# Cross-attention and experts: routing inside the batch bodies, fixed stretches per expert, and outputs summed by the expert blocks

### What is the reference?

```python
x = x + xattn(layernorm(x), ctx)          # x: 8 x 112 x 512, 16 heads, 375 keys in two parts
xn = layernorm(x)
gate = softmax(xn @ Wg + bg)              # 8 experts
topv, topi = top_k(gate, 2)
h = gelu(xn @ W1[e] + b1[e])              # 512 -> 1024
h = gelu(h @ W2[e] + b2[e])               # 1024 -> 1024
eo = h @ W3[e] + b3[e]                    # 1024 -> 512
x = x + sum over the two experts of topv * eo     # per token, 896 tokens
```

### Which lines change?

Each batch's routing (weights, top-2, rank among the tokens so far, slots) runs two bodies later, between the heads. `slots_d` has a fixed stretch of 1152 rows per expert, which starts as a running count `sofar`, so a slot is known as soon as the batch's own ranks are. A row is now 528 numbers: the 512 normalised values, the token's number and its eight gate weights. Only the first 256 rows of each stretch are pre-filled with rows that carry an out-of-range token number; sixteen indirect DMAs fill the 256 rows behind each expert's last row (never within the first 256) after the counts are known. `x1` with the residual is stored in `out` itself. Each expert block gathers its rows' sums so far from `out`, VectorE weighs its output and adds, and two indirect DMAs scatter the sums back; the final gathers, additions and stores go. Block j + 1's rows are read after the fills have landed, and GpSimd goes on to block j + 1 when the sums of block j have landed.

```diff
+REGION = 9 * P
+ROW = 528
+FAR = 4096
+FILLS = BLOCK // P
-        slots_d = nc.dram_tensor("slots_d", ((MAX_BLOCKS + 1) * BLOCK, D), F32).ap()
-        xn2_d = nc.dram_tensor("xn2_d", (B, L, D), F32).ap()
-        x1_d = nc.dram_tensor("x1_d", (B, L, D), F32).ap()
+        slots_d = nc.dram_tensor("slots_d", (E * REGION, ROW), F32).ap()
+        rows_out = out.rearrange("b l d -> (b l) d")
+        rows = sb("rows", [P, 2, ROW])
+        has_route = lambda b: b > FIRST + 1
# sync, body -1
-                    for r in range(0, ROWS, B):
-                        n = min(B, ROWS - r)
-                        sp.dma_start(by_partition[:, r:r + n, :], xr[:, :].unsqueeze(1).to_broadcast([P, n, D])).then_inc(S["zero_stored"], 16)
+                    for e in range(E):
+                        sp.dma_start(slots_d[e * REGION:e * REGION + BLOCK, :].rearrange("(p r) d -> p r d", p=P),
+                                     rows[:, 1, :].unsqueeze(1).to_broadcast([P, FILLS, ROW])).then_inc(S["zero_stored"], 16)
# sync, each tail
-                    sp.dma_start(x1_d[b - 1], x1[0:L, :]).then_inc(S["x1_stored"], 16)
-                    (xn2_d stored per batch, read back in the last body)
+                    sp.dma_start(out[b - 1], x1[0:L, :]).then_inc(S["x1_stored"], 16)
# sync, expert loop
-            sp.wait_ge(S["scattered"], 16 * 2 * B)
+            sp.wait_ge(scattered[0], 32 * (B // 2))
+            sp.wait_ge(scattered[1], 32 * (B // 2))
             sp.dma_start(xs, slots_d[0:BLOCK, :].rearrange("(t p) d -> p t d", p=P)).then_inc(S["xs_in"], 16)
...
+                    row = sp.value_load(rowi[0:1, bass.ds(j + 1, 1)], min_val=0, max_val=E * REGION - BLOCK)
+                    sp.wait_ge(S["filled"], 16 * FILLS * E)
                     sp.wait_ge(S["xT_ready"], j + 1)
-                    sp.dma_start(xs, slots_d[bass.ds((j + 1) * BLOCK, BLOCK), :].rearrange("(t p) d -> p t d", p=P)).then_inc(S["xs_in"], 16)
+                    sp.wait_ge(S["share_set"], 2 * j + 2)
+                    sp.dma_start(xs, slots_d[bass.ds(row, BLOCK), :].rearrange("(t p) d -> p t d", p=P)).then_inc(S["xs_in"], 16)
...
-                            sp.dma_start(slots_d[bass.ds(j * BLOCK, BLOCK), :].rearrange("(t p) d -> p t d", p=P), ys).then_inc(S["y_out"], 16)
...
-                    sp.wait_ge(S["y_out"], 16 * (j + 1))
+                    sp.wait_ge(S["added"], 32 * (j + 1))
...
-            for b in range(B):
-                sp.dma_start(rows_x[b][0:L, :], x1_d[b]).then_inc(S["x1_in"], 16)
-            for b in range(B):
-                sp.wait_ge(S["fin_b"], b + 1)
-                sp.dma_start(out[b], rows_x[b][0:L, :]).then_inc(S["out_done"], 16)
# gpsimd
+            def add_block(j):
+                e = pool.value_load(ebi[0:1, j:j + 1], min_val=0, max_val=E - 1)
+                pool.wait_ge(S["xs_in"], 16 * (j + 1))
+                pool.tensor_copy(tok[:, :], xs[:, :, D].bitcast(U32)).then_inc(S["share_set"], 1)
+                pool.tensor_copy(share[:, :], xs[:, :, bass.ds(e + (D + 1), 1)].rearrange("p t a -> p (t a)")).then_inc(S["share_set"], 1)
+                pool.wait_ge(S["share_set"], 2 * j + 2)
+                for t in range(2):
+                    pool.indirect_dma_start(
+                        out=sofar_out[:, t, :], out_offset=None, in_=rows_out,
+                        in_offset=bass.IndirectOffsetOnAxis(ap=tok[:, t:t + 1], axis=0),
+                        bounds_check=T - 1, oob_is_err=False).then_inc(S["gathered"], 16)
+                for t in range(2):
+                    pool.wait_ge(S["row_done"], 2 * j + t + 1)
+                    pool.indirect_dma_start(
+                        out=rows_out, out_offset=bass.IndirectOffsetOnAxis(ap=tok[:, t:t + 1], axis=0),
+                        in_=ys[:, t, :], in_offset=None, bounds_check=T - 1, oob_is_err=False).then_inc(S["added"], 16)
+                pool.wait_ge(S["added"], 32 * (j + 1))
+            def scatter(r):
+                pool.wait_ge(S["slotu_done"], r + 1)
+                for c in range(2):
+                    pool.indirect_dma_start(
+                        out=slots_d, out_offset=bass.IndirectOffsetOnAxis(ap=slotu[0:L, r % 2, c:c + 1], axis=0),
+                        in_=rows[0:L, r % 2, :], in_offset=None).then_inc(scattered[r % 2], 16)
+                    if h == 4 and has_route(b):
+                        scatter(b - 2)
+            scatter(LAST)
+            pool.wait_ge(S["fill_ready"], 1)
+            for t in range(FILLS):
+                for e in range(E):
+                    pool.indirect_dma_start(
+                        out=slots_d, out_offset=bass.IndirectOffsetOnAxis(ap=fillu[:, t, e:e + 1], axis=0),
+                        in_=rows[:, 0, :], in_offset=None).then_inc(S["filled"], 16)
# vector, in the bodies (batch r = b - 2): weights at head 1, choice at 2, slots at 3
+                    if h == 1 and has_route(b):
+                        gate_weights(b - 2)
+                    if h == 2 and has_route(b):
+                        gate_choice(b - 2)
+                    if h == 3 and has_route(b):
+                        gate_slots(b - 2)
+            def gate_slots(r):
+                dve.wait_ge(S["rank_ready"], r + 1)
+                dve.tensor_tensor(pick[0:L], bc(pvb[0:L, 0:E].unsqueeze(1), [L, 2, E]), sel[0:L], ALU.mult).then_inc(S["rank_read"], 1)
+                dve.tensor_tensor(sofar[0:L, :], sofar[0:L, :], msk[0:L, :], ALU.add).then_inc(S["g_sofar"], 1)
+                dve.wait_ge(S["rank_read"], r + 1)
+                dve.tensor_reduce(slotf[0:L, :], pick[0:L], AX.X, ALU.add).then_inc(S["slot_sum"], 1)
+                dve.wait_ge(S["slot_sum"], r + 1)
+                dve.tensor_copy(slotu[0:L, r % 2, :], slotf[0:L, :]).then_inc(S["slotu_done"], 1)
# vector, expert loop
+                            dve.wait_ge(S["gathered"], 32 * (j + 1))
+                            dve.wait_ge(S["y_sb"], j + 1)
+                            for t in range(2):
+                                dve.scalar_tensor_tensor(ys[:, t, :], ys[:, t, :], share[:, t:t + 1], sofar_out[:, t, :],
+                                                         ALU.mult, ALU.add).then_inc(S["row_done"], 1)
# tensor, at head 3
+            def rank(r):
+                pe.wait_ge(S["g_mask"], r + 1)
+                if r:
+                    pe.wait_ge(S["g_sofar"], r)
+                pe.matmul(pvb[0:L, 0:E], upper[0:L, 0:L], msk[0:L, :], start=True, stop=False)
+                pe.matmul(pvb[0:L, 0:E], ones[0:L, 0:L], sofar[0:L, :], start=False, stop=True).then_inc(S["rank_ready"], 1)
```

More of the change, by code:

```diff
@@ L133, in cross_attention_moe @@
         xl2 = sb("xl2", [P, 2, NC, B], F32R)
-        vlast = x1[0:B, :]
+        vlast = rows[0:B, 0, 0:D]
         off = [0]
@@ L173, in cross_attention_moe @@
                    halves[:, i, NC * IMGE:].rearrange("p (c k) -> p c k", c=NC)) for i in range(2))
[L176 to L181, removed]
@@ L190, in cross_attention_moe @@
-        slotu = sb("slotu", [P, 2, B], U32)
-        topw = sb("topw", [P, 2, B])
-        ebi = sb("ebi", [1, 16], I32)
+        lg, ex, top, msk, sofar = (sb(n, [P, E]) for n in ("lg", "ex", "top", "msk", "sofar"))
+        lmax, gsum, grec, far = (sb(n, [P, 1]) for n in ("lmax", "gsum", "grec", "far"))
+        ids = sb("ids", [P, B])
+        tif, slotf = sb("tif", [P, 2]), sb("slotf", [P, 2])
+        sel, pick = sb("sel", [P, 2, E]), sb("pick", [P, 2, E])
+        topi = sb("topi", [P, E], U32)
@@ new lines, in cross_attention_moe @@
+        slotu = sb("slotu", [P, 2, 2], U32)
+        fillu = sb("fillu", [P, FILLS, E], U32)
+        tok, share = sb("tok", [P, 2], U32), sb("share", [P, 2])
+        ebi, rowi = sb("ebi", [1, 16], I32), sb("rowi", [1, 16], I32)
+        weights_of = lambda p: rows[0:L, p, D + 1:D + 1 + E]
+        notbelow = scr[:, 0:64].rearrange("p (a b) -> p a b", a=E)
+        upto = scr[:, 64:128].rearrange("p (a b) -> p a b", a=E)
+        steps_at = scr[:, 128:128 + E * FULL].rearrange("p (a b) -> p a b", a=E)
@@ new lines, in cross_attention_moe @@
+        begun = scr[:, 160:160 + E * FULL].rearrange("p (a b) -> p a b", a=E)
+        nblk, ends = scr[:, 192:200], scr[:, 200:208]
+        fillm, places = scr[:, 208:216], scr[:, 216:216 + FILLS]
+        fillf = scr[:, 224:224 + FILLS * E].rearrange("p (t e) -> p t e", t=FILLS)
+        cmpb = scr[:, 256:256 + 16 * E].rearrange("p (j e) -> p j e", e=E)
+        before = scr[:, 384:384 + 16 * E].rearrange("p (j e) -> p j e", e=E)
+        ebf, begins, rowf, blocks = (scr[:, 512 + 16 * i:528 + 16 * i] for i in range(4))
@@ L196, in cross_attention_moe @@
         off[0] = even_at
         raw = [part(PIECE) for _ in range(4)]
-        back = scr[:, off[0]:off[0] + 6 * D].rearrange("p (b d) -> p b d", b=6)
-        rows_n = [back[:, i, :] for i in range(6)] + [xb, x1]
-        xs = part(2 * D).rearrange("p (t d) -> p t d", t=2)
+        xs = part(2 * ROW).rearrange("p (t d) -> p t d", t=2)
```

(159 more changed lines are left out.)

67 lines of the change are left out of this document (17 added, 50 removed).

### Where does the old version spend its time?

One profiled execution on the slowest core, in us unless ns is written; L12 is line 12 of the kernel. 1 busy time (PEld: TensorE's weight loads), 2 busy tenths in 40 slices (PEclk: granted clock), 3 DMA queues, 4 the chain that ended last, 5 costly groups with the idle time before them and its releaser, 6 DMA issues.

```text
span 892.5 us, 17072 instructions
## 1 busy us (share of the span) xinstructions
PE 761.7 (85%) x5918; PEld 665.3 (75%) x5918; DVE 589.7 (66%) x1192; ACT 492.1 (55%) x1116; POOL 156.9 (18%) x228
## 2 busy tenths in 40 slices
PE   3879899999999997740599999999999999999920
PEld 3657677777777775530599999999999999999920
DVE  4576787778787867462266667676757676767625
ACT  4466778687777777720255455554545464545510
POOL 3232333343342322017000000000000000000024
PEclk9999999999999998555699999999999999999975
DMA  6771101020102004076256565564656575656578
GB/s 227 257 274 42 57 22 57 21 67 12 66 12 67 12 22 160 25 241 220 80 173 206 204 217 212 195 238 170 232 180 243 188 247 181 227 175 239 188 247 258
DMA packets 33982, 137.51 MB, mean 154 GB/s; under 512 B 3712, under 2 KB 3728, under 8 KB 22928
## 3 DMA queue, kind: packets, MB, share of 16 engines
q1 hardware_dynamic: 31200, 129.23, 41.5%
q0 software_dynamic: 2736, 7.69, 3.0%
HBM read 115.36 MB, written 21.54 MB: 153 GB/s over the span
## 4 chain that ended last, share of the span: by engine, by line
PE 70%; DVE 12%; ACT 7%; issue 6%; DMA 3%; POOL 1%; SPq 1%; ACTq 0%; DVEq 0%; POOLq 0%
PE tiles L978 7%; PE tiles L979 7%; PE tiles L980 7%; PE scores L1227 4%; PE scores L1229 4%; PE scores L1228 4%; PE ptb L1086 4%; PE ptb L978 3%; PE pvb L979 3%; PE pvb L980 3%; PE pvb L978 3%; PE ptb L979 3%; PE ptb L980 3%; PE pvb L1107 2%; PE scores L1076 2%
## 5 line engine op out<-in xcount | busy, mean ns | idle before, releaser
L792 DVE TENSOR_TENSOR w<-scr,w 128x2048 fp32r<-128x2048 f32 x76 | 174.2, 2292 | 82.4 <-ACT w L588 82.4
L588 ACT ACTIVATE w<-scr 128x2048 fp32r<-128x2048 f32 x76 | 144.8, 1907 | 63.7 <-PE scores L1229 59.3
L574 ACT ACTIVATE scr<-scr,rsum 112x257 f32<-112x257 f32 x128 | 66.7, 521 | 55.6 <-DVE rsum L776 55.5
L978 PE MATMUL tiles<-c,w 128*128 128x256 f32 (+1 forms) x272 | 81.4, 299 | 17.3 <-DVE c L682 14.7
L514 POOL DMA_INDIRECT scr<-slots_d,slotu x16 | 15.7, 981 | 443.6 <-SPq L389 439.0
L980 PE MATMUL tiles<-w 128*128 128x256 f32 x288 | 81.6, 283 | 0.0
L978 PE MATMUL tiles<-w 128*128 128x256 f32 x288 | 81.6, 283 | 0.0
L979 PE MATMUL tiles<-w 128*128 128x256 f32 x288 | 81.6, 283 | 0.0
L1086 PE MATMUL ptb<-ident,scr 112*128 112x112 f32 x384 | 65.1, 281 | 16.2 <-ACT scr L582 14.9
L979 PE MATMUL tiles<-c,w 128*128 128x256 f32 (+1 forms) x272 | 78.6, 289 | 0.0
L980 PE MATMUL tiles<-c,w 128*128 128x256 f32 (+1 forms) x272 | 78.5, 289 | 0.0
(11 more groups left out here) (208 smaller groups left out, 2196.3 us busy)
## 6 DMA issues: line engine op xcount, KB each, us to landing
scr<-in_dram SPq DMA_DIRECT2D x86, 1024.0 KB, 4.8
slots_d<-xr SPq DMA_DIRECT2D x3, 2048.0 KB, 18.0
scr<-in_dram SPq DMA_DIRECT2D x8, 750.0 KB, 4.7
scr<-slots_d SPq DMA_DIRECT2D x10, 512.0 KB, 4.3
slots_d<-scr SPq DMA_DIRECT2D x9, 512.0 KB, 3.8
xn<-in_dram SPq DMA_DIRECT2D x10, 256.0 KB, 4.6
xb<-in_dram SPq DMA_DIRECT2D x8, 224.0 KB, 2.9
xr<-in_dram SPq DMA_DIRECT2D x8, 224.0 KB, 2.6
```

What stands on the lines that cost most here:

```text
L574: act.activation(probs[0:L, s, 0:IMG], probs[0:L, s, 0:IMG], ACT.Copy, scale=rsum[0:L, g, s, 0:1]).then_inc(S["normal_img"], 1)
L588: act.activation(EH[slot], raw[slot], ACT.Copy).then_inc(S["eh_done"], 1)
L792: dve.tensor_tensor(EL[slot], raw[slot], EH[slot].bitcast(F32), ALU.subtract).then_inc(S["el_done"], 1)
L978: pe.matmul(out, wh, xh, start=start, stop=False)
```

### How fast was the old version?

| what | value |
|---|---|
| time, median of 3 runs | 898.13 us (897.3 to 898.24) |
| the profiled execution's own time | 894.3 us |
| its span | 892.5 us |
| PE busy | 761.7 us (85%) |
| DVE busy | 589.7 us (66%) |
| ACT busy | 492.1 us (55%) |
| POOL busy | 156.9 us (18%) |
| bytes moved by DMA | 137.51 MB, mean 154 GB/s |

### What was predicted before the run?

The prediction took the experts as bound by TensorE and unchanged, with only the gaps around them shrinking: 898 - 21 (front) - 26 (end) + 9 (bodies) = 860 us, 8 in 10 between 847 and 876.

### Did it help?

Run time went down by 3.0%.

The changed kernel takes 869.64 us (median of 4 runs, 867.91 to 870.78) against 897.71 us before (4 runs, 895.21 to 898.24). The ratio is 0.9702, with a 95% interval of 0.9682 to 0.9722: 28.1 us or 3% faster.

A forecast was written before the change was run, and what follows sets the result against it.

The forecast's parts named there:

- the three terms: Ahead of the experts 21 us less, behind the last block 26 us less, in the attention bodies 9 us more.
- Front gap: Ahead of the experts, between slot numbers and block 0's input: shorter scatter and gate chains, 21 us less in all.
- fourteen scatters that leave the chain: Between slot numbers and block 0's input: only two scatters remain, 1.24 us apart, about 17 us less.
- a shorter gate chain: Last batch, before its slots: fewer elements, fourteen rank matmuls and some seventeen small VectorE steps gone, about 6 us less.
- the 2 us for contention: At block 0's input: sixteen fill scatters compete with it and hold back block 1's weights, 2 us more.
- End: Behind the last block: end about 10 us after 855.97 instead of 36.5, so 26 us less.
- Bodies: Each body from the third on and the one after the last: small VectorE operations, rank step, two scatters; 9 us more.
- the charge: 1.3 us for each of seven attention bodies, for the added gate work and scatters.
- Expert blocks: The experts from 435 to 854.5 us: bound by TensorE, their nine blocks and weight bytes stay.
- The named way to a slower kernel: In the nine expert blocks: waiting for the output's scatter delays weight loads by 3 us each, 27 us; slower: chance 0.05.
- The way to slower as a whole: Engines tied together in bodies (5 us each, 35 us) plus delayed weight loads (27 us): 913 us; slower: chance 0.05.

### Why was the prediction right in total, and where its steps missed?

**The main cause of the 28 us.** Two stretches without TensorE got shorter, by 19.0 and 19.9 us, and the attention bodies took 14.1 us of that back (this adds up to the 24.0 us between the two profiled executions; the medians lie 28.1 apart). Fourteen indirect scatters no longer stand between the slot numbers and the first expert block: with fourteen put back, the kernel took 883.19 us instead of 869.64, and the gap from the last gate matmuls to the first expert matmul was 39.0 us instead of 26.3 (45.3 before the change, where the gate's small steps were longer by 7.8 us too). The final gathers, additions and stores are gone: with them put back, the stretch behind the last block was 40.0 us instead of 18.1 (37.9 before the change), while the nine blocks took 424.7 us, from their first transposes, either way.

**The total.** Forecast were 860 us, between 847 and 876; measured were 869.64. The direction and the three stages that move were right; each of the three terms was off in size, all to the hopeful side.

**Front gap: forecast 21 us less, measured 19.0.** The forecast took 17 us for fourteen scatters that leave the chain and 6 us for a shorter gate chain, and charged 2 us for contention with the fills, the sixteen scatters that write blank rows behind each expert's last row. The gate chain gave 7.8 us (13.31 to 5.48). Slot numbers to input read fell from 23.91 to 7.10 us, by 16.8, which looks like the 17, but two misses offset each other in it, and that is luck. The scatters themselves gave 18.9 us (first start to last start 20.16, then 1.30), because the second of the old ones took 2.38 us beside a conversion of VectorE and not 0.93. The landing of the last one took 2.1 us back: the read followed 5.34 us behind its start instead of 3.28. With the fills held back it was still 5.32 us, so they are not the cause; whether the weight pieces under way are was not tried.

The step that failed is the 2 us for contention. Besides the 2.1 us of the landing, the input read took 9.19 us from issue to transposes instead of 3.51, 5.7 us more. Its neighbours are a 1 MB weight piece issued just ahead and the fill scatters. With the fills held back it took 5.87 us; with fourteen scatters put back, so that the weight piece was long over but the fills were beside it, 4.48. The Trainium skill, "DMA: Bandwidth & Descriptors", section "SWDGE vs HWDGE vs iDMA", says that each DMA engine takes turns between the queues that GpSimd feeds and those that SyncE feeds. The measured times agree in direction: without the fills of GpSimd's queue the read of SyncE's queue fell from 9.19 us to 5.87.

**End: forecast 26 us less, measured 19.9.** The forecast let the kernel end about 10 us behind the start of the last store. In the new trace that point answers to the start of VectorE's weighings behind its bias addition (851.8 us), and the end came 16.7 us behind it. What the forecast had named, two weighings, two scatters and their landing, took 9.2 us, within the 10: the first scatter took 2.92 us instead of 0.93, and the second, issued at 856.58, landed at 861.03. The step that failed is that nothing was charged behind this landing, where 7.5 us went by. SyncE's queue walked over the unused blocks until 864.93. The old trace already showed such a walk: the old store landed at 859.7 and the residual reads began only at 863.46. The longer wait was in no row that the forecast read: the trace's records end with a drain of GpSimd, which starts at 862.30 and takes 5.96 us, to 868.26.

From 864.93 on, 3.3 us long, the drain alone is left. In the kernel before, GpSimd's drain took 21.36 us (868.38 to 889.74, begun while its gathers were still under way) and was over before the stores were. What the drain waits for after the sums have landed was not tried.

**Bodies: forecast 9 us more, measured 14.1.** The step named the right thing, thirteen small VectorE operations, one rank step and two scatters per body, with little slack, and charged 1.3 us for each of seven. A middle body went from 41.4 to 43.0 us, 1.6 us. The kernel before, with dummy gate work but no scatter in its bodies, had middle bodies of 43.0 us too and took 908.94 us; with VectorE's operations alone they were 42.2 us, and it took 903.85. So the charge was too low by 0.3 us for a middle body, no cost of GpSimd's scatters shows there, and the cost is about half VectorE's chain and half the steps of ScalarE and TensorE that go with it.

The larger miss is the body of the last batch: 39.1 us before, 44.0 after, nearly four times the charge. The windows of that body (busy time of TensorE's matmuls and weight loads, VectorE, ScalarE and GpSimd, then granted clock) in the changed kernel, in two pieces:

```profile
323.40:347.60 24.20, 23.12 (x198) 18.28 (x197) 18.14 (x56) 17.55 (x62) 7.52 (x13) 1.00 0.04 11
347.60:367.40 19.80, 15.32 (x115) 10.56 (x113) 12.06 (x43) 12.70 (x48) 3.98 (x5) 0.57 0.52 194
```

and whole, in the kernel before:

```profile
315.70:354.80 39.10, 34.73 (x305) 26.26 (x304) 28.39 (x85) 29.52 (x105) 9.49 (x16) 0.91 0.23 83
```

A mean of 0.57 over 19.8 us is 17.0 us at the lower level (1.2 GHz) and the rest at 2.4 GHz; 0.91 over 39.1 us is 7.0 us at the lower level. Ahead of the fall TensorE was busy 23.1 of 24.2 us. In the changed kernel with fourteen scatters put back, whose bodies are the same, that body took 42.3 us at a mean of 0.88, which is 10.2 us at the lower level. So of the 4.9 us, 1.7 go with a longer stay at the lower clock in the profiled execution. The other 3.2 are there in both executions; part of them may go with the 3 us more at the lower level than before the change (10.2 against 7.0), and the runs do not separate that part.

**Expert blocks: forecast unchanged, measured +0.7 us** (419.5 to 420.2). The named way to a slower kernel, weight loads held back by 3 us in each block behind the scatter of the sums, did not come: TensorE was busy in 420.1 of the 420.2 us.

**The way to slower as a whole** put 5 us on each body for the lockstep of three engines. It did not come about: a middle body grew by 1.6 us. With VectorE's operations alone, VectorE's busy time in a middle body rose from 32.8 to 34.9 us and the body by only 0.8, so most of the added work fell into time in which TensorE did not wait for it.

### What carries over to other kernels?

A serial tail of indirect DMAs is worth about its count times the step between two of them (here 1.24 us) to the transfer that waits for the last one: fourteen put back delayed it by 17.4 us. TensorE lost only 12.7 of them, as the transfer itself was then quicker. When the chain gets shorter, the transfer behind it starts next to others that used to be over: price it by a row with neighbours, not by the quiet row of the kernel before. Small operations that are spread over a full pipeline are cheap each, but they are paid on every pass and on every engine that waits in turn (1.6 us a middle body here). At the end of a kernel, what comes behind the last landing belongs to the sum (7.5 us here).

### What did the runs show of the hardware that was not expected?

An indirect DMA whose issue begins during VectorE's conversion with two inputs in SBUF is stretched until that operation is over. Here the conversion is the subtraction on 128x2048 elements. Behind the last block the conversion ran from 853.10 to 855.39, and the scatter issued at 853.35 ended at 856.27, 0.88 us later; the next one, with VectorE idle, took 1.01. The first scatter of sums took 2.92 to 2.93 us in each of the nine blocks. In the first block's ending:

```profile
482.29 2.28 DVE L834 TENSOR_TENSOR w<-scr,w 128x2048 fp32r<-128x2048 f32 x1
```

```profile
482.55 2.93 POOL L470 DMA_INDIRECT out_dram<-scr,tok  x1 [44.38 <-DVE scr L1030]
485.78 1.15 POOL L470 DMA_INDIRECT out_dram<-scr,tok  x1 [0.30 <-issue]
```

The Trainium skill, "SBUF — State Buffer", section "Who interferes with whom", says that such a two-input operation contends with GpSimd's reads, and infers that it leaves the writing of descriptors alone. That GpSimd waits agrees with the first half. Against the inference, the issue of an indirect DMA waited as a whole, 2.93 us instead of 1.15, and the measurement decides. Which access of the indirect DMA waited was not tried. In the kernel before, a scatter that had begun 0.68 us ahead of a conversion was not held (1.09 us from 403.57), and the next one, begun during it, took 2.38.

GpSimd's last drain took 5.96 us although it had already waited for all of its transfers; in the run with fourteen more scatters it took 7.1 us.
